# Attention and graph layers on eight cores: DMA transposes from unit 16 on, two mask loads put off, GpSimd's joins ahead of its bias work, edge loads in two portions, one wait of VectorE narrowed

## The chip, the cores and the metric

The kernel runs on the eight cores of one Trainium2 chip. Each core computes one of eight batch items by itself, from the same weights and the same adjacency matrix; nothing passes between cores. The metric is the device time in microseconds of the slowest core, the median of several runs.

## The reference, cut to what matters

Two graph layers with a residual and a layer norm behind each. The first is masked attention over 1024 nodes with 8 heads of 32 columns; the second sums messages over the same adjacency matrix.

```python
# x: (8, 1024, 256) f32, adj: (1024, 1024) int32
q, k, v = split_heads(x @ Wq.T + bq), split_heads(x @ Wk.T + bk), split_heads(x @ Wv.T + bv)
scores = einsum('bhqd,bhkd->bhqk', q, k) / sqrt(32)
attn = softmax(where(adj == 0, -inf, scores), axis=-1)
x = layernorm(x + merge_heads(attn @ v) @ Wo.T + bo)

a, deg = adj.astype(f32), adj.sum(axis=1)
mi, mj = x @ W[:, :256].T, x @ W[:, 256:].T
x = layernorm(x + deg[None, :, None] * (mi + b) + einsum('ij,bjo->bio', a, mj))
```

## The kernel before, in words

The attention is cut into 64 units of one head and one tile of 128 query rows against all 1024 keys. Eight units (four heads, two query tiles) are an octet; two octets finish a pair of query tiles. The engines' programs are written out by hand as loops over the step `u`; at step u each engine does its share of several units at once, and semaphores alone hold the engines together. Per unit:

- TensorE (PE) makes 128x1024 scores in PSUM in two halves (`score`, L1038), into one of two buffers.
- VectorE (DVE) adds the mask, takes the row minimum and writes the result to a slot of a ring in SBUF (L759). From unit XBAR_FROM on the ring has five slots (the fifth lies in `wqk_sb`), and the write of unit e waits until the DMA transpose of unit e-5 has landed (`crossed_of`).
- ScalarE (ACT) takes the exponential in place (L624) and counts `probs_made`.
- PE transposes the probabilities, 128x128 at a time, into two of three PSUM banks (`turn`, L1025); ACT (L609, L613) and DVE (L784) copy them to `probsT`. For units before XBAR_FROM and from XBAR_END (56) on, all eight key tiles go this way.
- For the units between, the last two key tiles go by DMA: SyncE (SP) issues a DMA transpose (`cross`, L380) as soon as `probs_made` says so, then for each four units four DMAs that put halves together in `k_parts1` (`bring_together`, L391, counted in `paired_in`); GpSimd (POOL) copies these into `probsT` (`join`, L490 in octets of even number, L493 in odd ones). SP's two issues stand in its one stream behind its earlier loads.
- PE multiplies an octet's probabilities with the values into `pv` (`multiply`, L1014), two key tiles every second step; its last two key tiles wait for all four joins of the octet.

Around it stands, on POOL, the guard of empty rows (`know_edges`, `guard_cols`: PE then transposes `recip_cols`, L934), two multiplications of the bias by the degree (`scale_bias`, L473), the power for the layer norm (`deviation`, L465: DVE's `normalise`, L721, waits for it), the addition to the rows (`bias_x1`, L479), and DMA issues: loads of the mask tiles (`load_adj`, L414, used by ACT's degree sums at steps DEGREE_STEPS) and at step 58 of the eight tiles of the transposed adjacency matrix for the second layer (L529), into the places of the queries (tiles 0 to 3) and the keys (4 to 7). On DVE the first `attnT` (L778, octet 0) overwrites a place that held the low parts of the queries, and waits until the DMAs that copy heads 4 to 7 of the stacked operands have landed: those of SP and those of POOL. The low parts are read by POOL's copies; SP's read the high parts, in `w_sb`.

At the end PE sums the messages (L1047), and DVE and ACT normalise and SP sends the rows out.

Of the kernel before, what the change touches and what calls it, by code (L numbers as in the profile page):

```python
# [21 lines left out]
NT = N // P  # L22
# [10 lines left out]
OCT = 2 * HG  # L33
PAIRS = NT // 2
UNITS = H * NT
# [3 lines left out]
LAG = 3  # L39
PV_STEP = LAG + OCT  # L40
PV_BATCH = 2
XBAR_FROM, XBAR_END = 24, 56
PE_TILES, LONG_RING = NT - 2, 5
BEHIND = 4
EDGE_STEP, JOIN_STEPS, VALUES_STEP, EDGES_STEP = 9, (9, 10), 18, 58
BANKS = 3
RECIP_STEP, ATTN_STEP = 14, 17
STEPS = UNITS + PV_STEP + 1
# [21 lines left out]
POOL_AHEAD = 2  # L70
ADJ_AFTER = {3: 2, 5: 3}

DEGREE_STEPS = (6, 8, 11, 13, 26, 27, 34, 45)

# [64 lines left out]
def gnn_layers(nc, x, xT, adj, adjT, ident_in, wqk, bqk, wvT, bv, woT, bo, wijT, bias, out):  # L140

    with ExitStack() as ctx:
# [268 lines left out]
        def _(pool):  # L411
# [23 lines left out]

            stack(pool, True, adj_after)
            stack_late(pool, True)
            for t in range(4, NT):
                load_adj(t)

            def know_edges(o):
# [39 lines left out]
            def join(t):  # L481

                n, at = divmod(t - XBAR_FROM, 4)
                pool.wait_ge(paired_in[n % 2], 64 * (n // 2 + 1))

                pool.wait_ge(pv_made, t - OCT + 2)
                to = crossed_place(t)
                halves = paired[n % 2][:, :, at:at + 2, :, :]
                if t // OCT % 2 == 0:
                    pool.tensor_copy(to.rearrange("p u k (n b) -> p b u (k n)", b=2), halves.rearrange("p b u k n -> p b u (k n)")).then_inc(joined, 1)  # L490
                else:
                    for b in range(2):
                        copy = pool.tensor_copy(to.rearrange("p k u (n b) -> p b u k n", b=2)[:, b], halves[:, b])  # L493
                    copy.then_inc(joined, 1)
# [13 lines left out]
            for u in range(VALUES_STEP, STEPS):  # L508
                for s, work in ((EDGE_STEP, know_edges), (RECIP_STEP, guard_cols)):
                    o, at = divmod(u - s, OCT)  # L510
                    if at == 0 and 2 <= o < OCTETS:
                        work(o)
                for s, work in ((EPS_STEP - 1, scale_bias), (EPS_STEP + 1, deviation), (X1T_STEP + 1, bias_x1)):
                    p, at = divmod(u - s, 2 * OCT)
                    if at == 0 and 0 <= p < PAIRS - 1:
                        work(p)
                for j, s in enumerate(JOIN_STEPS):
                    if XBAR_FROM <= u - s < XBAR_END and (u - s) % 4 == 0:
                        join(u - s + 2 * j)
                if 0 <= u - VALUES_STEP < 4 * G:  # L520
                    order_values(u - VALUES_STEP)
                if u == EDGES_STEP:

                    pool.wait_ge(scored, UNITS - OCT)

                    n = (XBAR_END - XBAR_FROM) // 4 - 1
                    pool.wait_ge(paired_in[n % 2], 64 * (n // 2 + 1))
                    for t in range(NT):
                        pool.dma_start(edges[t], adjT[t * P:(t + 1) * P, :]).then_inc(edges_in[t], 16)  # L529
            for work in (scale_bias, deviation, bias_x1):  # L530
                work(PAIRS - 1)
# [128 lines left out]
        def _(dve):  # L660
# [88 lines left out]
            for u in range(STEPS):  # L749
# [19 lines left out]
                if at == 0 and 0 <= o < OCTETS:  # L769
                    dve.wait_ge(pv_made, OCT * (o + 1))  # L770
                    dve.wait_ge(recipT_kept, o + 1)
                    if o // 2 >= 2:
                        dve.wait_ge(wo_made, o // 2 - 1)
                    if o == 0:
                        for h in range(HG):
                            wait_stacked(dve, 1, h)
                            wait_late(dve, 1, h)
                    nc.vector.tensor_tensor(attnT[:, o // 2 % 2, o % 2, :], pv[:, 0:2 * P], recipT[:, :], ALU.mult).then_inc(attn_made, 1)  # L778
                t = u - LAG
                if 0 <= t < UNITS and t not in ACT_BOTH:  # L780
# [377 lines left out]
```

## Time and profile before

| what | value |
|---|---|
| median of 3 runs | 205.58 us (205.52 to 205.82) |
| the profiled execution's own time | 205.87 us |
| its span, slowest core (core 0) | 203.8 us |
| spans of the eight cores | 199.4 to 203.8 us |
| instructions | 4256 |
| busy: PE, DVE, ACT, POOL | 190.5, 140.0, 145.3, 84.0 us |

The median counts from launch to end, and the span from the first to the last instruction of one core; 2.07 us of the profiled execution's time lie outside it. "Busy" adds up an engine's instructions. Matmuls are pipelined, so PE's share tells that it is nearly always in use, not that it is at its peak. Where an instruction had to wait, a row shows the idle time ahead of it in brackets, with what ended it.

### The profile page before, as it was taken

What the parts mean: (1) busy time and instruction counts of PE and PEld (TensorE: products, weight loads), DVE (VectorE), ACT (ScalarE), POOL (GpSimd) and SP (SyncE); (2) the same over time, 40 slices, a digit from 0 to 9 for tenths busy, and PEclk for the clock granted to TensorE, in tenths of its full rate; (3) what the DMA queues carried; (4) which work ended last, traced back from release to release, by engine and by line L of the source; (5) the groups of instructions that cost most, each with busy time, mean ns of one, the idle gap of its engine ahead of it and who ended that gap; (6) DMA issues with size and microseconds to landing.
All of it is one profiled execution on the core that took longest, in us unless ns stands there. A gap on an engine that the chain in (4) does not pass through costs nothing.

```text
span 203.8 us, 4256 instructions; the slowest of 8 cores (199.4 to 203.8 us)
## 1 busy us (share of the span) xinstructions
PE 190.5 (93%) x1532; PEld 143.3 (70%) x1532; DVE 140.0 (69%) x291; ACT 145.3 (71%) x279; POOL 84.0 (41%) x139
## 2 busy tenths in 40 slices
PE   8799999999997999999997999999999969999990
PEld 8665997966774776766675776557777747699980
DVE  0046867798969798799894758999776741161584
ACT  2146787898994999979995699889779873201452
POOL 1327273929300089016436406654550992512000
PEclk9999999999999999999999999999999999999999
DMA  5789899988799403557669884657555499000023
GB/s 80 217 123 238 183 189 202 230 234 200 137 209 253 136 0 68 64 116 124 100 126 126 88 156 105 126 107 116 123 98 81 156 329 343 0 0 5 0 95 111
DMA packets 35108, 27.48 MB, mean 135 GB/s; under 512 B 20048, under 2 KB 29648, under 8 KB 34960
## 3 DMA queue, kind: packets, MB, share of 16 engines
q1 hardware_dynamic: 30192, 16.20, 38.1%
q0 software_dynamic: 4032, 10.10, 22.4%
q10 hardware_dynamic: 864, 0.92, 1.8%
q8 instruction: 12, 0.20, 0.5%
q14 instruction: 8, 0.07, 0.1%
HBM read 12.52 MB, written 1.05 MB: 67 GB/s over the span
## 4 chain that ended last, share of the span: by engine, by line
PE 33%; issue 31%; POOL 19%; DVE 7%; DMA 5%; ACT 1%; SPq 1%; POOLq 0%; DVEq 0%
PE bank L1025 6%; POOL probsT L493 5%; PE bank L879 4%; POOL probsT L490 4%; PE scores L1047 4%; PE bank L891 4%; PE bank L926 3%; PE pv L1014 3%; DMA wqk_sb<-wqk_dram 3%; PE scores L1038 3%; PE pv L879 3%; DMA k_parts<-xT_sb 2%; POOL wv_sb L500 2%; POOL deg_bias L473 2%; DVE stats L834 1%
## 5 line engine op out<-in xcount | busy, mean ns | idle before, releaser
L759 DVE CUSTOM_DVE_ANT_0 ring<-scores,mask 128x1024 f32<-128x1024 f32 x56 | 67.6, 1212 | 3.0 <-PE scores L1038 2.7
L624 ACT ACTIVATE ring<-ring,low 128x1024 f32<-128x1024 f32 x56 | 64.3, 1148 | 5.5 <-DVE low L759 5.4
L1025 PE MATMUL bank<-ident,ring 128*128 128x128 f32 x396 | 62.7, 277 | 1.9 <-DVE probsT L784 1.0
L1025 PEld LDWEIGHTS bank<-ident,ring 128*128 128x128 f32 x396 | 46.4, 140 | 20.9 <-issue 11.2
L1038 PE MATMUL scores<-k_stack,q_stack 128*128 128x512 f32 x128 | 59.3, 476 | 0.5 <-DVE low L759 0.5
L609 ACT ACTIVATE probsT<-bank 128x512 f32<-128x512 f32 (+1 forms) x64 | 34.5, 539 | 11.7 <-PE bank L1025 10.1
L784 DVE COPY probsT<-bank 128x512 f32<-128x512 f32 (+1 forms) x42 | 26.2, 624 | 9.7 <-PE bank L1025 9.4
L1014 PE MATMUL pv<-probsT,v_rows 128*32 128x256 f32 x448 | 29.8, 385 | 0.1
L1038 PEld LDWEIGHTS scores<-k_stack,q_stack 128*128 128x128 f32 x128 | 23.7, 190 | 2.0 <-DVE low L759 1.5
L1014 PEld LDWEIGHTS pv<-probsT,v_rows 128*32 128x32 f32 x448 | 12.0, 109 | 12.0 <-issue 6.6
L493 POOL COPY probsT<-k_parts 128x512 uint16<-128x512 uint16 x16 | 11.4, 773 | 12.5 <-DMA k_parts<-xT_sb 12.5
L490 POOL COPY probsT<-k_parts 128x1024 uint16<-128x1024 uint16 x8 | 10.7, 1361 | 14.1 <-DMA k_parts<-xT_sb 14.1
L926 PE MATMUL bank<-w_sb,x1T 128*128 128x256 f32 x64 | 15.5, 382 | 0.0
L926 PEld LDWEIGHTS bank<-w_sb,x1T 128*128 128x128 f32 x64 | 11.8, 190 | 2.0 <-issue 0.4
L613 ACT ACTIVATE probsT<-bank 128x384 f32<-128x384 f32 (+1 forms) x22 | 11.9, 539 | 1.4 <-PE bank L1025 1.0
L454 POOL TENSOR_TENSOR guard<-sums,recip 128x8 f32<-128x8 f32 x8 | 1.7, 208 | 26.7 <-DVE recip L793 26.7
L578 ACT ACTIVATE parts<-bank 128x256 fp32r<-128x256 f32 x8 | 3.1, 383 | 11.8 <-PE bank L926 11.8
L879 PE MATMUL bank<-xT_sb,wqk_sb 128*128 128x256 f32 (+1 forms) x32 | 10.0, 445 | 1.2 <-DMA wqk_sb<-wqk_dram 1.2
L778 DVE TENSOR_TENSOR attnT<-pv,recipT 128x256 f32<-128x256 f32 x8 | 3.4, 422 | 10.9 <-PE pv L1014 9.0
L624 ACT ACTIVATION_READ_ACCUMULATOR ring<-ring,low 128x1 f32 x56 | 10.8, 193 | 0.0
L728 DVE TENSOR_TENSOR parts<-bank,parts 128x256 fp32r<-128x256 f32 x8 | 3.4, 422 | 10.3 <-ACT parts L578 10.3
L759 DVE CUSTOM_DVE_ANT_0 wqk_sb<-scores,mask 128x1024 f32<-128x1024 f32 x8 | 9.7, 1207 | 0.1
(107 smaller groups left out, 276.2 us busy)
## 6 DMA issues: line engine op xcount, KB each, us to landing
k_parts<-xT_sb SPq DMA_DIRECT2D x32, 128.0 KB, 3.2
q_stack<-adjT_dram POOLq DMA_DIRECT2D x4, 512.0 KB, 7.0
k_stack<-adjT_dram POOLq DMA_DIRECT2D x4, 512.0 KB, 10.5
mask<-adj_dram POOLq DMA_DIRECT2D x6, 256.0 KB, 8.4
k_stack<-k_parts SPq DMA_DIRECT2D x8, 128.0 KB, 3.9
k_stack<-k_parts POOLq DMA_DIRECT2D x8, 128.0 KB, 3.5
rows<-x_dram SPq DMA_DIRECT2D x1, 1024.0 KB, 11.7
xT_sb<-xT_dram SPq DMA_DIRECT2D x3, 256.0 KB, 6.9
```

The lines of the kernel that those rows point to most:

```text
L490: pool.tensor_copy(to.rearrange("p u k (n b) -> p b u (k n)", b=2), halves.rearrange("p b u k n -> p b u (k n)")).then_inc(joined, 1)
L493: copy = pool.tensor_copy(to.rearrange("p k u (n b) -> p b u k n", b=2)[:, b], halves[:, b])
L609: nc.scalar.activation(turned_place(t, 0), turned_tiles(bank, t), ACT.Copy).then_inc(turned_kept[bank], 1)
L613: nc.scalar.activation(turned_place(t, 1), turned_tiles(bank, t), ACT.Copy).then_inc(turned_kept[bank], 1)
L624: act.activation(ring_of(e), ring_of(e), ACT.Exp, bias=low[:, e:e + 1], scale=-1.0, accum_out=sums[:, e // OCT % 2, e % OCT:e % OCT + 1]). ...
L759: nc.vector.tensor_tensor_reduce(ring_of(e), scores[:, e % 2, :], mask[:, query_tile(e), :], -SCALE, 3e38, ALU.add, ALU.min, low[:, e:e + ...
L784: nc.vector.tensor_copy(turned_place(t, 1), turned_tiles(bank, t)).then_inc(turned_kept[bank], 1)
L879: mm = nc.tensor.matmul(bank[:, 0:end - first].rearrange("p (i n) -> p i n", n=QUARTER), wqk_sb[:, g, "kq".index(kind), c, :], xT_sb[:, qu ...
L926: mm = nc.tensor.matmul(mlp_banks[t][:, cols], x1T[:, t // 2 % 2, c, t % 2 * P:(t % 2 + 1) * P], w_sb[:, c, cols], start=(c == 0), stop=(c ...
L1014: mm = nc.tensor.matmul(pv[h * DH:(h + 1) * DH, 0:2 * P], values(o, k)[:, h * DH:(h + 1) * DH], turned_of(o, h, k), start=(k == 0), stop=( ...
L1025: mm = nc.tensor.transpose(banks[bank][:, c * P:(c + 1) * P], ring_of(t)[:, k * P:(k + 1) * P], ident[:, :])
L1038: mm = nc.tensor.matmul(scores[:, u % 2, j * HALF:(j + 1) * HALF], q_stack[g][:, h, q * P:(q + 1) * P], k_stack[g][:, h, j * HALF:(j + 1) ...
```

## The change

It has five parts: DMA transposes begin with unit 16, so that octet 2 takes part; the loads of mask tiles 6 and 7 leave the place behind the stacking copies and stand at steps 22 and 34, each with a wait for as many exponentials; the joins of a step stand ahead of that step's `scale_bias`, `deviation` and `bias_x1`; of the edge tiles four are loaded at step 58 and four at step 62; and the first `attnT` waits for POOL's copies alone.

```diff
-XBAR_FROM, XBAR_END = 24, 56
+XBAR_FROM, XBAR_END = 16, 56
...
-EDGE_STEP, JOIN_STEPS, VALUES_STEP, EDGES_STEP = 9, (9, 10), 18, 58
+EDGE_STEP, JOIN_STEPS, VALUES_STEP, EDGES_STEPS = 9, (9, 10), 18, (58, 62)
...
+LAST_ADJ_STEPS = (22, 34)
...
-            for t in range(4, NT):
+            for t in range(4, NT - 2):
                 load_adj(t)
...
+                for j, s in enumerate(JOIN_STEPS):
+                    if XBAR_FROM <= u - s < XBAR_END and (u - s) % 4 == 0:
+                        join(u - s + 2 * j)
+                if u in LAST_ADJ_STEPS:
+                    pool.wait_ge(probs_made, u)
+                    load_adj(NT - 2 + LAST_ADJ_STEPS.index(u))
                 for s, work in ((EPS_STEP - 1, scale_bias), (EPS_STEP + 1, deviation), (X1T_STEP + 1, bias_x1)):
                     p, at = divmod(u - s, 2 * OCT)
                     if at == 0 and 0 <= p < PAIRS - 1:
                         work(p)
-                for j, s in enumerate(JOIN_STEPS):
-                    if XBAR_FROM <= u - s < XBAR_END and (u - s) % 4 == 0:
-                        join(u - s + 2 * j)
...
-                if u == EDGES_STEP:
-                    pool.wait_ge(scored, UNITS - OCT)
-                    n = (XBAR_END - XBAR_FROM) // 4 - 1
-                    pool.wait_ge(paired_in[n % 2], 64 * (n // 2 + 1))
-                    for t in range(NT):
+                if u in EDGES_STEPS:
+                    if u == EDGES_STEPS[0]:
+                        pool.wait_ge(scored, UNITS - OCT)
+                        n = (XBAR_END - XBAR_FROM) // 4 - 1
+                        pool.wait_ge(paired_in[n % 2], 64 * (n // 2 + 1))
+                    for t in range(4) if u == EDGES_STEPS[0] else range(4, NT):
                         pool.dma_start(edges[t], adjT[t * P:(t + 1) * P, :]).then_inc(edges_in[t], 16)
...
                         for h in range(HG):
-                            wait_stacked(dve, 1, h)
-                            wait_late(dve, 1, h)
+                            dve.wait_ge(pool_stacked[1][h], len(POOL_STACKS) * 16)
+                            dve.wait_ge(pool_late[1][h], len(POOL_LATE) * 16)
```

On DVE, the ring writes of units 20 to 22 before (`ISA ring`; `ISA low` is its accumulator's read, `COPY` a turned half):

```order
L759 ISA ring,low<-scores,mask 128x1024 [waits scored]
L759 ISA low 128x1
L784 COPY probsT<-bank 128x512 [waits turned_made1]
L759 ISA ring,low<-scores,mask 128x1024 [waits scored]
L759 ISA low 128x1
L784 COPY probsT<-bank 128x512 [waits turned_made0]
L793 RECIPROCAL recip<-sums 128x16 [waits cols_made,edge_known,probs_made]
L759 ISA ring,low<-scores,mask 128x1024 [waits scored]
```

The same place of the changed kernel:

```order
L765 ISA wqk_sb,low<-scores,mask 128x1024 [waits scored]
L765 ISA low 128x1
L791 COPY probsT<-bank 128x384 [waits turned_made1]
L765 ISA ring,low<-scores,mask 128x1024 [waits crossed_in0,scored]
L765 ISA low 128x1
L791 COPY probsT<-bank 128x384 [waits turned_made0]
L800 RECIPROCAL recip<-sums 128x16 [waits cols_made,edge_known,probs_made]
L765 ISA ring,low<-scores,mask 128x1024 [waits crossed_in1,scored]
```

The copies are 384 columns wide, unit 20 goes to the fifth slot, and the writes of units 21 and 22 wait for the DMA transposes of units 16 and 17 too.

On POOL, steps 33 to 38 before (a pair of `COPY` of line 493 is one join of octet 3):

```order
L447 TENSOR_SCALAR sums<-low 128x8 [waits guard_made,lowered]
L473 TENSOR_SCALAR deg_bias<-bias_sb,deg 128x256 [waits deg_made]
L473 TENSOR_SCALAR deg_bias<-bias_sb,deg 128x256
L493 COPY probsT<-k_parts 128x2x2x128 [waits pv_made,paired_in0]
L493 COPY probsT<-k_parts 128x2x2x128
L493 COPY probsT<-k_parts 128x2x2x128 [waits pv_made,paired_in0]
L493 COPY probsT<-k_parts 128x2x2x128
L465 TENSOR_TENSOR rstd<-var_eps,neg_half 128x2 [waits eps_made]
```

And of the changed kernel:

```order
L448 TENSOR_SCALAR sums<-low 128x8 [waits guard_made,lowered]
L494 COPY probsT<-k_parts 128x2x2x128 [waits pv_made,paired_in0]
L494 COPY probsT<-k_parts 128x2x2x128
L474 TENSOR_SCALAR deg_bias<-bias_sb,deg 128x256 [waits deg_made]
L474 TENSOR_SCALAR deg_bias<-bias_sb,deg 128x256
L494 COPY probsT<-k_parts 128x2x2x128 [waits pv_made,paired_in0]
L494 COPY probsT<-k_parts 128x2x2x128
L415 DMA mask<-adj_dram 128x1024 [waits probs_made]
L466 TENSOR_TENSOR rstd<-var_eps,neg_half 128x2 [waits eps_made]
```

The degree products moved from ahead of the first join to behind it, and the load of mask tile 7 came in ahead of the power.

On POOL, steps 58 to 65 before (line 490 is a join of octet 6, line 529 an edge tile):

```order
L529 DMA q_stack<-adjT_dram 128x1024 [waits paired_in1,scored]
L529 DMA q_stack<-adjT_dram 128x1024 x3
L529 DMA k_stack<-adjT_dram 128x1024 x4
L490 COPY probsT<-k_parts 128x2x2x256 [waits pv_made,paired_in1]
L454 TENSOR_TENSOR guard<-sums,recip 128x8 [waits edge_known,recip_made]
L459 TENSOR_TENSOR recip_cols<-recip,guard 128x256 [waits recipT_made,guard_made]
L490 COPY probsT<-k_parts 128x2x2x256 [waits pv_made,paired_in1]
```

And of the changed kernel:

```order
L535 DMA q_stack<-adjT_dram 128x1024 [waits paired_in1,scored]
L535 DMA q_stack<-adjT_dram 128x1024 x3
L491 COPY probsT<-k_parts 128x2x2x256 [waits pv_made,paired_in1]
L455 TENSOR_TENSOR guard<-sums,recip 128x8 [waits edge_known,recip_made]
L460 TENSOR_TENSOR recip_cols<-recip,guard 128x256 [waits recipT_made,guard_made]
L491 COPY probsT<-k_parts 128x2x2x256 [waits pv_made,paired_in1]
L535 DMA k_stack<-adjT_dram 128x1024 x4
```

Four issues of edge tiles moved from ahead of both joins and the guard to behind them.

## Rows read from the trace of the kernel before

**Rows 1.** The page's first part: engines' busy time, share of span and instructions.

```profile
PE 190.5 (93%) x1532; PEld 143.3 (70%) x1532; DVE 140.0 (69%) x291; ACT 145.3 (71%) x279; POOL 84.0 (41%) x139
```

**Rows 2.** What PE waited for on core 0: total us, times, longest.

```profile
PE pv L1014 <- POOL probsT L493: 1.3, 1, 1.3
...
PE bank L1025 <- DVE probsT L784: 1.0, 1, 1.0
...
PE bank L934 <- POOL recip_cols L459: 0.8, 1, 0.8
PE pv L1014 <- POOL probsT L490: 0.8, 1, 0.8
PE scores L1038 <- DVE low L759: 0.5, 1, 0.5
```

**Rows 3.** Two of the eight cores: span and mean granted clock.

```profile
core 1: 199.5 us, clock 0.995
...
core 7: 203.8 us, clock 0.985
```

**Rows 4.** What PE waited for on core 7, its longest waits.

```profile
PE pv L1014 <- POOL probsT L493: 1.2, 1, 1.2
...
PE bank L934 <- POOL recip_cols L459: 0.9, 1, 0.9
```

**Rows 5.** Core 7, one stretch: engines' busy us, granted clock, DMA share, GB/s.

```profile
160.00:170.00 10.00, 8.32 (x63) 6.08 (x65) 3.75 (x13) 5.99 (x12) 7.03 (x11) 0.83 1.03 312
```

**Rows 6.** DVE on core 0 in order of time: start, us, instruction, idle before.

```profile
61.05 0.42 DVE L778 TENSOR_TENSOR attnT<-pv,recipT 128x256 f32<-128x256 f32 x1 [1.92 <-DMA q_stack<-w_sb]
...
69.94 1.22 DVE L759 CUSTOM_DVE_ANT_0 ring<-scores,mask 128x1024 f32<-128x1024 f32 x1
```

**Rows 7.** PE in order of time: a half's transposes, four tiles and three.

```profile
50.66 0.60 PE L1025 MATMUL bank<-ident,ring 128*128 128x128 f32 x4
...
89.53 0.49 PE L1025 MATMUL bank<-ident,wqk_sb 128*128 128x128 f32 x3
```

**Rows 8.** DMA issues: queue, count, KB each, median us to landing.

```profile
mask<-adj_dram POOLq DMA_DIRECT2D x6, 256.0 KB, 8.4
...
w_sb<-wijT_dram SPq DMA_DIRECT2D x1, 512.0 KB, 9.6
xT_sb<-ring SPq DMA_TRANSPOSE x26, 3.0
```

**Rows 9.** SP's queue on core 0 in order of time.

```profile
60.98 0.33 SPq L349 DMA_DIRECT2D w_sb<-wijT_dram  x1
78.30 3.25 SPq L380 DMA_TRANSPOSE xT_sb<-ring  x2
```

**Rows 10.** Core 0, one stretch, columns as for core 7 above.

```profile
52.00:57.00 5.00, 4.81 (x43) 3.48 (x42) 5.00 (x10) 5.00 (x11) 0.82 (x2) 1.00 0.85 131
```

**Rows 11.** POOL on core 0 in order of time, steps 33 to 38.

```profile
92.53 1.83 POOL L473 TENSOR_SCALAR deg_bias<-bias_sb,deg 128x256 f32<-128x256 f32 x2
95.47 2.82 POOL L493 COPY probsT<-k_parts 128x512 uint16<-128x512 uint16 x4 [1.10 <-DMA k_parts<-xT_sb]
98.22 0.73 POOL L465 TENSOR_TENSOR rstd<-var_eps,neg_half 128x2 f32<-128x2 f32 x1
...
107.33 1.28 POOL L479 TENSOR_TENSOR rows<-rows,deg_bias 128x512 f32<-128x512 f32 x1
```

**Rows 12.** DVE and then PE on core 0: the first normalising and its transposes.

```profile
100.08 0.73 DVE L721 TENSOR_SCALAR rows<-rows,moments,rstd 128x256 f32<-128x256 f32 x2
...
101.59 0.60 PE L916 MATMUL bank<-ident,rows 128*128 128x128 f32 x4
```

**Rows 13.** POOL on core 0 in order of time, steps 58 to 62.

```profile
158.01 2.26 POOL L529 DMA_DIRECT2D q_stack<-adjT_dram  x4 [5.68 <-DMA k_parts<-xT_sb]
160.26 2.12 POOL L529 DMA_DIRECT2D k_stack<-adjT_dram  x4
```

## The prediction, made before the changed kernel ran

> **What bounds the kernel now.** I began with the page's shares of busy time: PE 190.5 us, 93% of the span, no other engine above 145.3 [rows 1]. The reader is to see there that PE is hardly ever free, so two things alone can shorten the run: fewer PE instructions, or fewer of the moments in which PE stands still. The list of PE's waits on the slowest core names these moments [rows 2]: 1.3 us for a join of an octet of odd number, 0.8 for one of an even octet, 0.8 for the guard's columns, and 1.0 + 0.5 for DVE's copy and row minimum. That is 4.4 us. The spans of the cores say the same from the other side [rows 3]: core 1 has the same program and needs 199.5 us. Core 7 needs as long as core 0 with fewer waits; it waited 1.2 us for the odd octet's join and 0.9 for the guard's columns [rows 4], and for the even octet's join 0.8 as core 0 does; its granted clock was 0.83 over the ten microseconds from 160 to 170 [rows 5], where the last two of these waits lie. With two levels, full speed and half, 0.83 of full over 10 us is 1.7 us of work lost.
>
> Next I asked what ended each wait. DVE's first `attnT` at 61.05 sat idle for 1.92 us until a DMA of SP's had landed [rows 6], and PE's waits of 1.0 and 0.5 us stand right behind it. At steps 33 to 38 the order of time shows POOL adding the bias for 1.28 us at 107.33, between the two last joins of octet 3 [rows 11]; PE's 1.3 us end with the second of them. At step 58 POOL issues eight edge tiles, 2.26 + 2.12 us, and only then goes on to the join, the guard and the last join for which PE waits 0.8 and 0.8 [rows 13].
>
> **The change part by part.** The sum is made against the profiled execution, 205.87 us with its span of 203.8; the median of the runs is 0.29 lower.
>
> *Fewer transposes on PE.* Four transposes of a half last 0.60 us to the end of the last, three last 0.49 [rows 7]: 0.11 us each. Units 16 to 23 lose two each, 16 x 0.11 = 1.76 us. PE's list of waits [rows 2] has none there but those behind the `attnT`, and DVE's and ACT's copies become narrower too. Bounds: 0 if another engine sets the pace in this octet, 1.76 if PE does; I take 1.76.
>
> *The first `attnT`.* The transfer that ended the wait is `q_stack<-w_sb`, SP's copies of the high parts [rows 6]; what it still waits for are POOL's copies of the low parts, and these are not what ended the wait. So the wait goes: between 1.5 us (what PE shows) and 1.92 (what DVE shows). I take 1.5. On cores such as 1 and 7, which show no such wait, it gains nothing.
>
> *Joins ahead of bias.* At 107.33 the 1.28 us go behind the join; PE's 1.3 us go with it. But the same edit moves a cost to step 33. There the degree products (1.83 us at 92.53) ran while POOL waited for the paired halves, whose join began at 95.47 [rows 11]; they cost nothing. Now they stand between two joins, and the load of mask tile 7 stands behind them. The power for the layer norm ended at 98.22 + 0.73 = 98.95. In the new order it ends at 95.47 + 1.41 (a join, half of 2.82) + 1.83 + 1.41 + 0.57 (an issue, a quarter of 2.26 [rows 13]) + 0.73 = 101.42. DVE normalises at 100.08 and PE turns the result at 101.59, which is 0.78 after the 0.73 us of normalising [rows 12]. So DVE is 1.34 us late, and PE between 1.34 - 0.78 = 0.56 and 1.34; behind DVE's normalising stands the next row minimum, for which PE's scores wait. I take 0.9 as a new loss.
>
> *Edges in two portions.* The 2.12 us of the second four go behind the last join, which is more than PE's 0.8 + 0.8. Gain 1.6 us. What they now delay on POOL is the next octet's guard and one power; both are used some steps later, and the edge tiles 4 to 7 are read in the last sums only. I put this at nothing; without that cover it would be at most the 2.12 us.
>
> *Mask tiles 6 and 7 later.* Two transfers of 256 KB [rows 8] leave the crowded stretch from 52 to 57 us, in which 131 KB moved each microsecond [rows 10]: 2.0 us of all DMA engines each, 4.0 together. They come back at steps 22 and 34, beside transposes. The tile of step 22 stands eleven steps ahead of the place where octet 2's joins are used, and costs nothing. The tile of step 34 meets the halves of units 28 to 31: a delay between 0 and 2.0 us of the last join of octet 3, from which PE's own lateness (0.9) is taken off. I take 0.4.
>
> *Earlier DMA transposes.* The first now belongs to unit 16 and is issued at about 61, right behind the 512 KB of `w_sb`, instead of at 78.30 [rows 9]. Unit 21's ring write waits for it. That write stood at 69.94 [rows 6]; 1.92 us less for the `attnT` and three turned units less by 0.22 each bring it to about 67.4. `w_sb` landed at 60.98 + 9.6 = 70.6 [rows 8, 9]. If all 4.0 us set free go to SP's queue it lands at 66.6, and the transpose between then and 3.0 us later [rows 8], 69.6. So DVE waits between 0 and 2.2 us; if the masks' absence helped nothing, it would be 70.6 + 3.0 - 67.4 = 6.2. I take the middle, 1.1, for DVE and half of it, 0.5, for PE, which has turns and values to go on with before it lacks scores.
>
> Octet 2's last join stands behind the guard of step 30, as in octets 4 and 6. PE waited for a join of this kind once only [rows 2], in octet 6, behind the edges; so I put nothing there.
>
> **Sum.** Gains 1.76 + 1.5 + 1.3 + 1.6 = 6.16. Losses 0.9 + 0.4 + 0.5 = 1.8. Net 4.4: core 0 would end at 199.4, the time is 205.87 - 4.4 = 201.5, and 0.29 less for the median: **201.2 us**. Core 7 gains 2.9 + 1.76 - 1.8 = 2.9, and 1.7 more if the clock no longer falls: 199.2. Both ends meet, which is why I trust the slowest core to follow.
>
> **The rivals.**
> - *No new waits.* The three losses are absorbed, as most of DVE's and POOL's idle time is here: 201.2 - 1.8 = 199.4. For it speaks that PE waits for DVE little today; against it the sum at step 33, which has no slack left beyond 0.78.
> - *The clock falls on some core.* If a new PE pause, or one that stays, makes it fall as on core 7, one core keeps the 1.7 us: 203.8 - 2.9 + 2.07 - 0.29 = 202.7.
> - *DVE sets the pace in octet 2.* Then the 1.76 us are not realised: 203.0.
> - *The weights hold the transposes up.* If the loads gain only half of the 4.0 us, DVE waits 4.2 at unit 21 and PE, having run out of scores to make, 3.5 or so: 3.0 more than in the sum, 204.2. 
> - *Slower.* The same place at its upper end: 6.2 us at unit 21, all of them PE's, and with the 0.9 and 0.4 that is 7.5 of losses against 6.16 of gains: 1.3 slower, 205.87 + 1.3 - 0.29 = 206.9. It decides from a wait of about 4.9 us on (6.16 - 1.3), that is, if the first transpose lands later than 72.3. Against it speaks that 4.0 us of transfers leave the stretch.
> - *Nothing happens.* PE's pauses reappear elsewhere in full: 205.6.
>
> **How the numbers follow.** Forecast (200.2 to 202.2): 0.42. No new waits (199.0 to 200.2): 0.20. Clock: 0.13. Weights: 0.10. DVE: 0.05. Slower: 0.06. Nothing: 0.04. The lower end is a little under the case without new waits, since DVE's 1.92 may count in place of PE's 1.5; the upper end takes in the clock, DVE and part of the weights: 199.0 to 203.8. Every case but the last two is faster: 0.90; within 0.2% (0.4 us, about what a measurement of this kernel can tell from no change) 0.04; slower 0.06.
>
> **What the profile of the changed kernel would show.** PE's instructions fewer by 16 transposes and as many weight loads; no idle time ahead of the first `attnT`; PE's waits for the guard's columns and for joins gone; the power of the first pair ending later than DVE's normalising wants it, so that DVE's L721 row shows a new idle time of about 1.3 us; DVE's ring write of unit 21 waiting 0 to 2 us for a DMA; no stretch of half clock ahead of the end. I am wrong if the first transpose lands more than 2 us behind unit 21's scores, if PE's waits for joins stay above 1 us in sum, or if the mask tiles put off hold up the pairs.

## The result, and the profile after

The changed kernel takes 209.08 us (median of 4 runs) against 205.70 of the kernel before on the same chip: ratio 1.0114, 95% interval 1.0064 to 1.0164. It is slower by 1.1%, clear of the noise; the prediction said 201.2 us and named 203.8 as the upper end. In some executions part of the cores ran slowed from start to end: the medians take these in (one on either side here, so their quotient is 1.016), the ratios leave them out, and a kernel with too few others has no ratio and is read on its undisturbed cores. The profiled execution took 209.92 us. Two of its eight cores, span and mean granted clock:

```profile
core 1: 203.9 us, clock 0.990
...
core 5: 208.0 us, clock 0.980
```

Core 1 lies 4.4 us above its value in [rows 3], and every core is at 203.9 or more. So all cores got slower, and the slowest is to be asked why. Which one that is changes: in two other executions, of 208.25 and 207.65 us, it was core 6 and core 4. What PE waited for on core 5 (total us, times, longest):

```profile
PE scores L1045 <- DVE low L765: 4.3, 1, 4.3
PE bank L923 <- DVE rows L727: 1.9, 1, 1.9
...
PE pv L1021 <- POOL probsT L491: 0.7, 1, 0.7
```

The waits of [rows 2] for the odd octet's join, the guard's columns at the end and DVE's copy are not in this list. New ones stand there, the longest for a row minimum. DVE on the same core in order of time (start, us, instruction, idle before) shows where:

```profile
76.72 1.22 DVE L765 CUSTOM_DVE_ANT_0 ring<-scores,mask 128x1024 f32<-128x1024 f32 x1
...
84.33 1.23 DVE L765 CUSTOM_DVE_ANT_0 ring<-scores,mask 128x1024 f32<-128x1024 f32 x1 [5.13 <-DMA xT_sb<-ring]
```

The ring write of unit 27 at 84.33 waited 5.13 us for the DMA transpose of unit 22. All DMA issues on core 5 between 74 and 80 us (count, KB each, median us to landing), the same kinds as in [rows 8]:

```profile
k_parts<-xT_sb SPq DMA_DIRECT2D x2, 128.0 KB, 3.1
mask<-adj_dram POOLq DMA_DIRECT2D x1, 256.0 KB, 8.1
wv_sb<-v_rows POOLq DMA_DIRECT2D x7, 32.0 KB, 7.5
xT_sb<-ring SPq DMA_TRANSPOSE x4, 8.4
```

The transposes take 8.4 us where [rows 8] has 3.0 (on the other seven cores 3.0 to 7.4; the mask tile 5.8 to 8.1), beside the mask tile of step 22 and small loads by which POOL orders the last two key tiles of the values (`order_values`, eight in all, steps 18 to 25). POOL in order of time:

```profile
77.43 0.59 POOL L415 DMA_DIRECT2D mask<-adj_dram  x1
...
93.10 1.36 POOL L491 COPY probsT<-k_parts 128x1024 uint16<-128x1024 uint16 x1 [10.15 <-DMA k_parts<-xT_sb]
94.40 0.20 POOL L455 TENSOR_TENSOR guard<-sums,recip 128x8 f32<-128x8 f32 x1
94.67 0.62 POOL L460 TENSOR_TENSOR recip_cols<-recip,guard 128x256 f32<-128x256 f32 x1
95.23 1.34 POOL L491 COPY probsT<-k_parts 128x1024 uint16<-128x1024 uint16 x1
```

The late transposes make the halves of units 20 to 23 late, POOL stands idle 10.15 us ahead of their join, and the guard and the last join of octet 2 stand behind it. What this does to the clock, on core 5, one row for six microseconds (engines' busy us, granted clock, DMA share, GB/s, as in [rows 5]):

```profile
78.00:84.00 6.00, 3.34 (x34) 1.99 (x30) 0.56 (x1) 3.95 (x9) 4.95 (x8) 0.96 1.26 74
84.00:90.00 6.00, 4.38 (x12) 3.57 (x13) 3.61 (x7) 2.86 (x5) 0.00 (x0) 0.50 0.57 123
...
96.00:102.00 6.00, 5.33 (x53) 3.37 (x53) 5.40 (x15) 5.44 (x12) 1.73 (x4) 1.00 0.69 147
```

PE was busy for 3.34 of the first six microseconds, and then 4.38 of the next six at half clock: 2.2 us of work lost on top of the 4.3. The DMA column tells of the crowding: 74 GB/s at a share of 1.26, while 96 to 102 moves 147 at 0.69. Each core shows half clock behind a PE wait in octet 2 or 3 (seven between 83 and 94 us, core 1 at 104); in the kernel before only core 7 shows it [rows 5], one core's last microseconds apart.

### The profile page after: what moved, and what is told of

Same layout as the page of the kernel before. It is cut to its first block and busy times, and to the rows that moved or that the text cites. A ratio compares the mean times of both kernels' runs of the same rounds, so it can differ in the third digit from the quotient of the medians.

```text
span 208.0 us, 4259 instructions; the slowest of 8 cores (203.9 to 208.0 us)
## 1 busy us (share of the span) xinstructions
PE 192.2 (92%) x1516; PEld 143.0 (69%) x1516; DVE 139.5 (67%) x291; ACT 144.4 (69%) x279; POOL 89.6 (43%) x143
## 5 line engine op out<-in xcount | busy, mean ns | idle before, releaser
L765 DVE CUSTOM_DVE_ANT_0 ring<-scores,mask 128x1024 f32<-128x1024 f32 x55 | 66.3, 1210 | 7.8 <-DMA xT_sb<-ring 5.1
L1032 PE MATMUL bank<-ident,ring 128*128 128x128 f32 x376 | 60.2, 279 | 1.1 <-ACT ring L630 0.5
L1032 PEld LDWEIGHTS bank<-ident,ring 128*128 128x128 f32 x376 | 44.4, 141 | 19.7 <-issue 11.4
L615 ACT ACTIVATE probsT<-bank 128x384 f32<-128x384 f32 (+1 forms) x64 | 33.6, 526 | 12.0 <-PE bank L1032 10.5
L791 DVE COPY probsT<-bank 128x384 f32<-128x384 f32 (+1 forms) x42 | 25.2, 601 | 9.7 <-PE bank L1032 9.3
L1021 PE MATMUL pv<-probsT,v_rows 128*32 128x256 f32 x432 | 28.7, 385 | 0.0
L491 POOL COPY probsT<-k_parts 128x1024 uint16<-128x1024 uint16 x12 | 16.1, 1356 | 22.9 <-DMA k_parts<-xT_sb 22.9
L619 ACT ACTIVATE probsT<-bank 128x384 f32<-128x384 f32 (+1 forms) x22 | 11.8, 536 | 1.4 <-PE bank L1032 1.0
L765 DVE CUSTOM_DVE_ANT_0 wqk_sb<-scores,mask 128x1024 f32<-128x1024 f32 x9 | 10.9, 1214 | 0.3 <-PE scores L1045 0.3
L630 ACT ACTIVATE wqk_sb<-wqk_sb,low 128x1024 f32<-128x1024 f32 x9 | 10.4, 1150 | 0.7 <-DVE low L765 0.7
L1032 PE MATMUL bank<-ident,wqk_sb 128*128 128x128 f32 x56 | 9.5, 280 | 0.2 <-ACT probsT L615 0.2
```

Source lines behind the costliest of these rows:

```text
L615: nc.scalar.activation(turned_place(t, 0), turned_tiles(bank, t), ACT.Copy).then_inc(turned_kept[bank], 1)
L619: nc.scalar.activation(turned_place(t, 1), turned_tiles(bank, t), ACT.Copy).then_inc(turned_kept[bank], 1)
L630: act.activation(ring_of(e), ring_of(e), ACT.Exp, bias=low[:, e:e + 1], scale=-1.0, accum_out=sums[:, e // OCT % 2, e % OCT:e % OCT + 1]). ...
L765: nc.vector.tensor_tensor_reduce(ring_of(e), scores[:, e % 2, :], mask[:, query_tile(e), :], -SCALE, 3e38, ALU.add, ALU.min, low[:, e:e + ...
L791: nc.vector.tensor_copy(turned_place(t, 1), turned_tiles(bank, t)).then_inc(turned_kept[bank], 1)
L1021: mm = nc.tensor.matmul(pv[h * DH:(h + 1) * DH, 0:2 * P], values(o, k)[:, h * DH:(h + 1) * DH], turned_of(o, h, k), start=(k == 0), stop=( ...
```

## The experiments

My theory after this reading (A): a mask tile in flight holds the transposes and the halves. Rivals: octet 2 in itself is too tight, with or without the tile (B); the joins' new place costs (C). Each ratio is against the kernel before on the same chip (its median is 205.7 us beside the change and 206.4 to 208.1 beside the others). The last column is a stage: the time from DVE's ring write of unit 16 to that of unit 40 in the profiled execution, the least and the most of the cores read.

| kernel | ratio | interval | cores with half clock behind a wait | units 16 to 40, us |
|---|---|---|---|---|
| the change | 1.0114 | 1.0064 to 1.0164 | 8 | 53.7 to 57.8 |
| masks early | 1.0210 | 1.0085 to 1.0335 | 7 | 52.9 to 55.6 |
| transposes from 24 | 1.0000 | 0.9937 to 1.0063 | 1 | 50.5 to 51.7 |
| bias first | 1.0222 | 1.0119 to 1.0324 | 8 | 50.5 to 56.8 |
| two edits | 0.9892 | 0.9856 to 0.9929 | 0 | 49.4 to 49.5 |
| two edits, joins ahead | 0.9879 | 0.9847 to 0.9911 | 0 | 49.8 to 50.2 |
| two edits, late masks | 1.0005 | 0.9980 to 1.0030 | 5 | 49.5 to 49.9 |
| the same, plain copy at step 34 | 0.9889 | 0.9814 to 0.9964 | 0 | 49.5 to 49.6 |
| masks early, weights on ScalarE | 1.0113 | 1.0053 to 1.0174 | 6 | 53.2 to 56.7 (cores 4 to 7) |
| late masks in quarters | 1.0101 | 1.0038 to 1.0165 | 5 | 52.1 to 55.2 |
| the change, plain copies | 1.0104 | 1.0055 to 1.0152 | 4 | 51.5 to 54.6 |
| all out of the way | 1.0060 | 1.0015 to 1.0104 | 5 | 51.3 to 56.7 |
| two edits, joins behind the power | 0.9843 | 0.9777 to 0.9909 | 0 | 49.4 to 49.6 |

**One part undone, or two alone.** Masks early: the change with its third part, the two late loads, undone (`for t in range(4, NT): load_adj(t)`).

> The changed kernel with mask tiles 6 and 7 loaded where they were before, behind the stacking copies. Theory 1 (a mask tile's load, in flight among the transposes of octet 2, holds them up by 4 to 5 us, and the clock falls behind the waits that follow): PE's waits for the guard's columns and the join at 90 to 95 go; DVE now waits at unit 21 instead, 2 to 6 us, because the weights land at about 70 again; time 202 to 206. Theory 2 (octet 2's own chain of SP issues, joins and guard is too long, whatever is loaded): the waits at 90 to 95 stay, 207 to 210.

Transposes from 24: `XBAR_FROM, XBAR_END = 24, 56`, all else as changed.

> The changed kernel with the DMA transposes from unit 24 on, as before; all other parts stay, the late mask tiles too. Theories 1 and 2 both say that the waits at 85 to 95 go with octet 2's transposes: 201 to 204. Theory 3 (the joins ahead of the bias make the first power late, and that is what costs and lets the clock fall): PE's wait at the first normalising, 0.6 to 2 us, stays with a fall of the clock behind it, 204 to 207.

Bias first: `scale_bias`, `deviation` and `bias_x1` ahead of the joins again.

> The changed kernel with the degree products, the power and the addition to the rows ahead of the joins of their step, as before. Theories 1 and 2: the waits at 85 to 95 stay, only the 0.8 to 2 us at the first normalising go and up to 1.3 us at octet 3's last join come back: 206 to 210. Theory 3: most of the loss goes, 201 to 204.

Two edits: the kernel before with the edges in two portions and the narrowed `attnT` wait alone.

> The kernel before with two parts of the change alone: the first attnT waits for POOL's copies alone, and the edge tiles are loaded in two portions. All theories: PE's 1.0 + 0.5 us behind the attnT and its 0.8 + 0.8 at the last joins go, 1.3 at octet 3's join stays: 202.0 to 203.5. If it stays above 205, these two parts are worth less than the sum said.

All four missed the times that I expected, in part because the kernel before itself needs 208.1 us on this chip. Against it, transposes from 24 were to gain and came out even, and masks early and bias first, by medians of 211.0 and 212.0 us, are slower. The two edits gain 1.1%, some 2.2 us, instead of the 3.1 (1.5 + 1.6) of the sum: the waits that they were to remove are gone, but other cores, with waits of their own for joins and rows, now end last.

With the masks early the waits between 84 and 95 us are gone on seven cores (0.5 us stays on one), but the kernel is no faster. DVE on its core 6, unit 21, in place of the row of 69.94 in [rows 6]:

```profile
70.73 1.23 DVE L761 CUSTOM_DVE_ANT_0 ring<-scores,mask 128x1024 f32<-128x1024 f32 x1 [3.59 <-DMA xT_sb<-ring]
```

So the two tiles stand in the way of the weights and of the first transposes when they are early, and of octet 2 when they are late. That removes the wait that theory A names and not the time: A alone does not carry the loss. Transposes from 24 gets 1.1% back, the two edits alone 2.2%, and these leave no core with half clock. Bias first brings the odd octet's join wait back (2.1 us on core 5) and keeps octet 2's: C is not the cause of the loss.

The stage tells where the time goes. Ring writes of units 16, 24 and 40 on core 2 of the change:

```profile
57.38 1.21 DVE L765 CUSTOM_DVE_ANT_0 ring<-scores,mask 128x1024 f32<-128x1024 f32 x1
...
72.04 1.21 DVE L765 CUSTOM_DVE_ANT_0 ring<-scores,mask 128x1024 f32<-128x1024 f32 x1
...
113.61 1.22 DVE L765 CUSTOM_DVE_ANT_0 wqk_sb<-scores,mask 128x1024 f32<-128x1024 f32 x1
```

The same units on core 2 of the two edits:

```profile
57.88 1.22 DVE L760 CUSTOM_DVE_ANT_0 ring<-scores,mask 128x1024 f32<-128x1024 f32 x1
...
73.69 1.22 DVE L760 CUSTOM_DVE_ANT_0 ring<-scores,mask 128x1024 f32<-128x1024 f32 x1
...
107.34 1.22 DVE L760 CUSTOM_DVE_ANT_0 ring<-scores,mask 128x1024 f32<-128x1024 f32 x1
```

The first eight units are quicker in the change, 14.7 us against 15.8, and the 24 together slower, 56.2 against 49.5: what the fewer transposes save is lost several times over from unit 24 on, where the late halves of octet 2 are wanted. In the table no kernel with transposes from 16 stays under 50.5 us on any core; the two edits, with late tiles or without, and with the joins in either new place, need 49.4 to 50.2.

**What lies between 1.0000 and 0.9892.** Two edits, joins ahead:

```diff
+                for j, s in enumerate(JOIN_STEPS):
+                    if XBAR_FROM <= u - s < XBAR_END and (u - s) % 4 == 0:
+                        join(u - s + 2 * j)
                 for s, work in ((EPS_STEP - 1, scale_bias), (EPS_STEP + 1, deviation), (X1T_STEP + 1, bias_x1)):
...
-                for j, s in enumerate(JOIN_STEPS):
-                    if XBAR_FROM <= u - s < XBAR_END and (u - s) % 4 == 0:
-                        join(u - s + 2 * j)
```

> The two good edits (attnT's narrowed wait, edges in two portions) plus the joins ahead of the bias work; transposes from unit 24, all masks early. Theory that the late mask tile of step 34 made the kernel with transposes from 24 worse than the two edits alone: here no recip_cols wait at 108 to 111 us, octet 3's join wait gone, only the normalise waits of 0.5 to 1.5 us at 100 and 0.3 to 1.3 at 140; ratio 0.985 to 0.993, about that of the two edits. Rival, that the joins' new place costs by itself: ratio 0.996 to 1.003, with a fall of the clock behind the normalise waits.

Two edits, late masks: `LAST_ADJ_STEPS` and its loads added to the two edits, with the bias ahead of the joins.

> The two good edits plus the two late mask loads at steps 22 and 34; transposes from unit 24, bias work ahead of the joins. Theory that a mask tile in flight holds the transposes and pairs: the tile of step 22 meets no transpose before about 78 us, so no wait at 84 to 95; the tile of step 34 meets them, pairs land in 5 to 6 us instead of 3, waits of 1 to 2.5 us for recip_cols or the joins at 108 to 116 on most cores and the clock falls on some; ratio 0.994 to 1.003. Rival, that the tiles cost nothing: 0.987 to 0.992, as the two edits alone.

Plain copy: in that kernel the tile of step 34 isn't converted (run twice; the first run gave no ratio).

```diff
-                    load_adj(NT - 1)
+                    pool.dma_start(mask[:, NT - 1, :].bitcast(I32), adj[(NT - 1) * P:NT * P, 0:HALF])
```

> The kernel with two good edits and late tiles, transposes from unit 24, the tile of step 34 a plain copy of 256 KB (the last tile's mask and degrees are then not those of the reference), once more because the first run shared a disturbed chip. If the conversion is what makes the tile costly: copy in about 4 us, join wait under 1.3 us, no fall of the clock, ratio 0.987 to 0.993, against 1.0005 with the conversion. Rival, any load: 0.998 to 1.003.

The joins' place costs nothing, and the late tiles cost 1.1% (0.9892 to 1.0005); the plain copy tells that it is the one of step 34. What PE waited for on core 3 with the late masks:

```profile
PE pv L1020 <- POOL probsT L494: 2.1, 1, 2.1
...
PE bank L940 <- POOL recip_cols L460: 0.9, 1, 0.9
```

Its DMA issues from 94 to 101 us:

```profile
k_parts<-xT_sb SPq DMA_DIRECT2D x4, 128.0 KB, 5.8
mask<-adj_dram POOLq DMA_DIRECT2D x1, 256.0 KB, 6.2
xT_sb<-ring SPq DMA_TRANSPOSE x3, 5.1
```

The same core with the plain copy, what is left of these waits:

```profile
PE pv L1023 <- POOL probsT L494: 0.6, 1, 0.6
```

And its issues from 95 to 102 us:

```profile
k_parts<-xT_sb SPq DMA_DIRECT2D x4, 128.0 KB, 3.4
mask<-adj_dram POOLq DMA_DIRECT2D x1, 256.0 KB, 4.1
xT_sb<-ring SPq DMA_TRANSPOSE x3, 3.1
```

The copy writes the same 256 KB and reads half as much; it lands in 4.1 us instead of 6.2, the halves in 3.4 instead of 5.8, and the kernel is back at the two edits' ratio (the intervals with and without conversion, 0.9980 to 1.0030 and 0.9814 to 0.9964, lie just apart). The int32 words that the converting load reads, or the conversion itself, are the price here; the run can't part these two. Core 3 is one of the better ones: elsewhere the join's wait is up to 1.9 us with the plain copy (core 5), where I expected it under 1.3, and up to 1.5 in the two edits, and no clock fell behind these. The tile of step 22 is harmless here: no wait above 0.4 us between 84 and 95 on any core, since only the first transposes of octet 3 fall into its flight, and nothing waits for these yet.

**What holds octet 2.** Weights on ScalarE: masks early, and `w_sb` loaded from ScalarE's queue at step 20, so that no transpose stands behind it on SP's.

> The changed kernel with all masks early and w_sb's load issued by ScalarE on its own queue at step 20 instead of by SyncE ahead of the first transpose. If what held unit 21 in the kernel with early masks was the order on SyncE's queue: the waits of 1.6 to 4.7 us at 72 to 74 us are gone, none up to 95, no fall of the clock there, ratio 0.980 to 0.992. If any 512 KB load in flight beside the transposes holds them: transposes issued at 67 to 75 us land in 6 us or more, DVE waits 1 to 4 us at units 24 to 27, the clock falls; ratio 1.00 to 1.02.

Late masks in quarters: the change with each late tile cut by columns into four loads, two steps apart.

> The changed kernel with each of its two late mask loads split by columns into four loads of 64 KB, two steps apart (steps 22, 24, 26, 28 and 34, 36, 38, 40). Theory that one mask tile in flight holds transposes and pairs for as long as it lasts: transposes land in 5 us or less, the waits at 84 to 95 us shrink under 1 us, the clock falls on few cores; ratio 0.985 to 0.997. Rival, that octet 2's own chain of transposes, pairs and joins is too long: waits of 2 to 4 us at 84 to 86 and 1 to 2.6 at 92 to 95 stay, ratio 1.005 to 1.02.

The change with the eight value loads early, right behind the first octet's guard:

```diff
             for o in range(2):
                 know_edges(o)
                 guard_cols(o)
+                if o == 0:
+                    for n in range(4 * G):
+                        order_values(n)
```

> The changed kernel with only the eight small loads moved to about 55 us; both late mask tiles stay. If the mask tile alone holds octet 2: transposes issued at 75 to 79 us still land in 6 to 8 us, waits of 1 to 4 us at 84 to 95 and the clock's falls stay, ratio 1.003 to 1.015. Rival, that the eight loads were the larger part: those transposes land in under 4.5 us, waits under 1 us, ratio 0.985 to 0.998.

Weights on ScalarE and the value loads early together:

> The changed kernel with all masks early, w_sb's load on ScalarE's queue at step 20, and GpSimd's eight small loads that order the last values (wv_sb from v_rows) moved from steps 18 to 25 to right after the first octet's guard, about 55 us. Theory that every transfer in flight beside the transposes of units 20 to 23 slows them: with these eight gone as well, those transposes land in about 3 us instead of 4 to 6, no wait at 82 to 84 and none for recip_cols or joins at 91 to 93 (each over 0.5 us before); normalise waits of 1 to 3 us at 105 and 143 may stay; ratio 0.985 to 1.000. Rival, that units 16 to 23 make a chain too long by itself: transposes at 3 us and waits of 1 to 2 us at 91 to 93 all the same, ratio 1.005 to 1.015.

The change with plain copies for both late tiles:

> The changed kernel with both late mask tiles replaced by plain copies of 256 KB into the same places (their masks and degrees are then not those of the reference). If the converting load is what holds octet 2: copies land in 4 us instead of 6 to 8, transposes of units 21 to 23 in 4 to 5 us, waits at 84 to 95 about half, ratio 0.992 to 1.003. Rival, that any load there, with the eight small ones, holds them as long: waits as in the changed kernel, ratio 1.005 to 1.016.

Two of these five have no ratio. I read cores 4 to 7 of the weights on ScalarE, cores 0, 1, 4 and 5 of the change with the value loads early, and cores 2, 3, 6 and 7 of the two together. PE's waits for the guard's columns are the measure, since the last join's 0.8 to 0.9 us follow on nearly every core that has them. First the DMA issues of 74 to 80 us on core 4 with the weights on ScalarE, where the value loads are the only other transfer beside the halves:

```profile
wv_sb<-v_rows POOLq DMA_DIRECT2D x7, 32.0 KB, 3.5
xT_sb<-ring SPq DMA_TRANSPOSE x4, 4.1
```

Its wait:

```profile
PE bank L939 <- POOL recip_cols L458: 1.9, 1, 1.9
```

Core 0 of the change with the value loads early, where the mask tile is in flight and they are not:

```profile
PE bank L942 <- POOL recip_cols L460: 2.4, 1, 2.4
...
PE pv L1022 <- POOL probsT L491: 0.8, 1, 0.8
```

And core 2 with neither in the way:

```profile
PE bank L940 <- POOL recip_cols L458: 1.0, 1, 1.0
...
PE pv L1020 <- POOL probsT L489: 0.8, 1, 0.8
```

Over the cores read the columns came late by 1.8 to 2.4 us with the mask tile alone (three cores), by 0.9 to 1.9 with the value loads alone (four), by 0.8 and 1.0 with neither (two), and in the change, with both, by 0.8 to 2.5 (seven). So A fits the size of the wait: the tile adds to it, the value loads perhaps; these are few cores, and the ranges overlap. What did not return is time. Cutting the tile in quarters leaves up to 2.5 us for the columns, though no PE wait for a row minimum above 0.3 there, and the plain copies leave up to 2.4, with a ratio of 1.0104 against the change's 1.0114. So conversion, the price at step 34, isn't the price in octet 2: the plain copies land there in 4.9 to 6.0 us, and the transposes still take 3.5 to 4.7.

B fits the floor: 1.0 + 0.8 us stay on core 2, and 0.8 + 0.8 on core 7, where nothing crosses the transposes from 71 us on. This floor isn't isolated. In that run the first four transposes landed up to 7.5 us after issue, with the early masks and `w_sb` in flight, and that lateness is handed on (on the other two cores read PE waited 1.8 and 5.2 us at 71 to 76 us). SP's queue on that core 2 shows a reason:

```profile
71.06 1.40 SPq L390 DMA_DIRECT2D k_parts<-xT_sb  x2
72.50 1.29 SPq L379 DMA_TRANSPOSE xT_sb<-ring  x1
73.84 1.26 SPq L390 DMA_DIRECT2D k_parts<-xT_sb  x2
75.14 4.83 SPq L379 DMA_TRANSPOSE xT_sb<-ring  x3
80.74 1.26 SPq L390 DMA_DIRECT2D k_parts<-xT_sb  x2
82.05 1.29 SPq L379 DMA_TRANSPOSE xT_sb<-wqk_sb  x1
```

A transpose holds SP for 1.29 us (one of the three at 75.14 for 2.11) and a pair of halves for 1.26, and from 71 to 83 us SP is free for about 0.9. Eight transposes and eight halves an octet are 8 x 1.29 + 4 x 1.26 = 15.4 us, and octet 2 of the changed kernel passes in 14.7 where nothing waits (ring writes of units 16 and 24 on its core 2 at 57.38 and 72.04). That SP's stream is the floor is argued from these rows; a lighter stream wasn't tried.

**Whether early transposes can pay.** The power ahead of the joins (`scale_bias`, `deviation`, then the joins, then `bias_x1`), on top of the kernel with the weights on ScalarE and the value loads early:

> As values_early, with the scaled bias and the power (rstd) ahead of the joins again and only the bias addition behind them. If the normalise waits come from the power standing behind a join that waits for its pairs: they vanish or fall under 0.5 us, the joins stay 1.8 us later at one step in 16, ratio 0.978 to 0.992 and 0.5 to 1.5% below values_early. Rival, that they come from VectorE's own lag: they stay, same ratio as values_early.

All out of the way: that kernel with `w_sb` loaded at step 30.

> Transposes from unit 16 with the masks early, the eight small loads at 55 us, the power ahead of the joins, and w_sb's load on ScalarE's queue at step 30, about 86 us, where it meets only the transposes of the fourth octet. Theory that only transfers in flight beside the transposes of units 16 to 23 hold them: those of 16 to 19 land in under 6 us, those of 20 to 23 in 3, waits at 71 to 75 and at 90 to 93 under 0.6 us, no fall of the clock, ratio 0.975 to 0.987. Rival, that mask tiles 4 to 7, still landing until 65 us, or w_sb at its new place hold them as much: waits of 1 to 3 us, ratio 0.99 to 1.01.

The first has no ratio either; its waits for the normalised rows fell from 0.7 to 2.0 us to 0.5 at most, as expected. But PE still waits 1.6 to 5.1 us at 71 to 75 us on seven cores, and nothing shows the gain that I expected. The second is slower than before by 0.6%: the masks, early, still hold the first transposes (8.9 to 10.8 us for unit 16 on seven cores), and PE waits behind them, here on core 4 at unit 21:

```profile
PE scores L1048 <- DVE low L768: 3.0, 1, 3.0
```

On core 2, where unit 16's took 7.3 us, the wait for a row minimum comes at 99.6 instead, behind `w_sb`'s new place, and octet 2's join is late again:

```profile
PE scores L1048 <- DVE low L768: 1.1, 1, 1.1
...
PE pv L1024 <- POOL probsT L489: 0.8, 1, 0.8
```

The expectation was missed: no order of the loads that I tried gives the early transposes their gain.

**A version that beats both.** Two edits, joins behind the power and ahead of the bias addition:

```diff
-                for s, work in ((EPS_STEP - 1, scale_bias), (EPS_STEP + 1, deviation), (X1T_STEP + 1, bias_x1)):
+                for s, work in ((EPS_STEP - 1, scale_bias), (EPS_STEP + 1, deviation)):
...
+                for j, s in enumerate(JOIN_STEPS):
+                    if XBAR_FROM <= u - s < XBAR_END and (u - s) % 4 == 0:
+                        join(u - s + 2 * j)
+                for s, work in ((X1T_STEP + 1, bias_x1),):
```

> The two good edits, with the joins ahead of the bias addition but behind the scaled bias and the power; transposes from unit 24, masks early. Theory that joins ahead of everything trade the join's wait at 109 us for a normalise wait of up to 1.1 us at 137: here both are gone (each under 0.4 us), ratio 0.984 to 0.989. Rival, that the order of GpSimd's work no longer bounds once the edges are split: 0.987 to 0.992, as with the joins ahead of all.

203.84 us against 207.06, ratio 0.9843 (0.9777 to 0.9909). The fastest and the slowest of its cores:

```profile
core 5: 201.5 us, clock 0.996
...
core 7: 199.4 us, clock 0.992
```

The cores now lie within 2.1 us of each other; before it was 4.4 (203.8 to 199.4). Whether it is better than with the joins ahead of all (0.9879) the intervals do not tell. A join wait of 0.8 us is left on core 3, and on core 5 one of 0.5 for the columns and 0.8 for octet 4's join, so the expectation of none above 0.4 was missed on these two.

## Why the prediction was wrong, step by step

Against the two edits (0.9892) the late tiles cost 1.1% (1.0005 with them, and 1.0000 with the joins ahead as well), and the transposes from unit 16 on another 1.1% (1.0114). The shares hold in this order only: with transposes from 16, early masks (1.0210) or plain copies (1.0104) bring nothing back. By the steps of the prediction:

- *Octet 2's transposes on time at no cost: "the tile of step 22 ... costs nothing", and for its last join "so I put nothing there"*: **the step that failed.** I asked when the tile's data and the joins are used, not which transfers fly beside them, and compared octet 2 with octets 4 and 6, which last 16.4 and 16.1 us on core 1 of the two edits; octet 2 lasts 14.7. On core 5 the tile lands in 8.1 us, the transposes beside it and the value loads take 8.4 instead of 3.0, and PE loses 4.3 us, with half clock behind it; on the other cores the columns and the join come 1.6 to 3.3 us late in sum. Units 16 to 40 take 53.7 to 57.8 us where the two edits need 49.4 to 49.5, and each kernel with transposes from 16 that has a ratio, whatever the order of its loads, is slower than the one before (1.0060 to 1.0222). So the loss belongs to octet 2's transposes; how much of it is the tile's, the value loads', the weights' or SP's full stream stays open. One of my three signs of being wrong, that the mask tiles put off hold up the pairs, is what came.
- *The tile of step 34, 0.4 us*: failed in size. With transposes from 24 it costs 1.1%, some 2.3 us.
- *"Slower"*, the rival of 0.06, has the time's direction and not its reason: it wanted 6.2 us at unit 21, where PE waited on one core, for 0.7.
- *Fewer transposes, 1.76 us*: the gain is real and a little smaller. From the ring write of unit 16 to that of 24 the two edits need 15.8 us on every core and the change 14.7 where nothing waits: 1.1. PE's turns lag three units, and another 0.2 comes by unit 32: some 1.4 in all.
- *The first `attnT`, 1.5 us*: right for the wait. Its row on core 0 has no idle time left, against 1.92 in [rows 6]:

```profile
59.62 0.42 DVE L785 TENSOR_TENSOR attnT<-pv,recipT 128x256 f32<-128x256 f32 x1
```

- *Edges in two portions, 1.6 us*: right for the wait, though this part and the one above together shorten the time by 2.2 us and not by 3.1. The second four stand behind both joins, as [rows 13] didn't have them, and no wait is left there (core 5):

```profile
162.15 2.27 POOL L535 DMA_DIRECT2D q_stack<-adjT_dram  x4 [4.63 <-DMA k_parts<-xT_sb]
164.42 1.37 POOL L491 COPY probsT<-k_parts 128x1024 uint16<-128x1024 uint16 x1
...
167.68 1.35 POOL L491 COPY probsT<-k_parts 128x1024 uint16<-128x1024 uint16 x1
168.95 2.19 POOL L535 DMA_DIRECT2D k_stack<-adjT_dram  x4
```

- *Joins ahead of bias, 1.3 us of gain and 0.9 of loss*: both were seen. The odd octet's join wait went, and PE waited for normalised rows for 1.7 us on core 1, 1.9 on core 5, and 0.6 and 0.3 on cores 2 and 4, near 100 us; core 0 waited 1.3, at the second such place, 142 us. With late joins the loss can pass 0.9; without late tiles it is 1.0 at most (two edits, joins ahead).
- *Weights ahead of the first transpose, 0.5 us*: right in kind. `w_sb`, issued at 61.54 on core 0, landed 5.1 us later at 66.6. That is the time worked out for the case that all 4.0 us set free go to SP's queue, in part by chance: the load was issued 0.56 us later than before and was in flight 4.5 us less. On every core the first transpose landed behind `w_sb`, by 0.5 to 2.1 us. Unit 21's write waited 1.73 us on core 4, nothing on six cores, so the wait was mostly nearer to 0 than to 2.2, and on core 0:

```profile
68.85 1.22 DVE L765 CUSTOM_DVE_ANT_0 ring<-scores,mask 128x1024 f32<-128x1024 f32 x1 [0.74 <-DMA xT_sb<-ring]
```

  In the kernel with the masks early the same write waited 3.59 on core 6.
- *The clock*: I held a fall for a rival on one core (1.7 us). It came on all eight: on seven behind octet 2's waits, which I hadn't forecast, and on core 1 behind that for the normalised rows, which I had put at 0.56 to 1.34 and which lasted 1.7.

At step 34 transposes take 2.7 to 3.1 us over the cores of the two edits, 3.0 to 5.1 beside the converting load and 2.7 to 4.3 beside the plain copy. The page "DMA: Bandwidth & Descriptors" of the Trainium skill, section "Queues, rings and completion order", says that each DMA engine goes round between the queue rows that have work, taking a packet from one and then a packet from the next. By that rule a load on POOL's row stretches what SP's row has in flight; the trace agrees for the converting load, and for the plain copy on some cores only.

## What to carry to other kernels

Price a moved load by what flies beside it, not by when its data are wanted: list the transfers beside it (here of some 8 us) and what slack each has. A price found in one place is not yet the price in another: the plain copy paid at step 34 and not in octet 2. Before an engine's work is shifted to a DMA queue, add up its queue's issues for one period and compare with the period's length. And a PE wait of one or two microseconds is to be counted with the half clock that may follow it: the four kernels here that show no half clock behind a wait are the four that are faster than the one before.

## What the runs showed of the hardware

At step 34, over the eight cores, a 256 KB load that converts int32 to bf16 lands in 4.7 to 6.2 us, with the halves beside it in 3.7 to 5.8 and the transposes in 3.0 to 5.1; a plain copy of 256 KB lands in 3.5 to 4.9, with halves in 3.1 to 4.9 and transposes in 2.7 to 4.3; with neither, halves take 3.1 to 3.6 and transposes 2.7 to 3.1. In octet 2, with the value loads beside them too, the converting load takes 5.8 to 8.1 and the plain copy 4.9 to 6.0. A DMA transpose of 128 x 256 f32 mostly holds SP's stream for 1.29 us and a copy of 128 KB for 0.63, so a stream of both was nearly full from 71 to 83 us. On core 5 of the change PE stood idle from 82 to 84 us, and the granted clock was 0.50, half of full speed, from 84 to 90; waits of 1.5 us (two edits, core 4) and 1.9 (plain copy at step 34, core 5) had no fall behind them.
